# A one-layer language-model tower: LoRA gathers, the last tile's transposes and two final tiles moved in the expert stage, table warm-ups added, and all loops written out

## The edit

The eight LoRA row gathers of the next sequence's first four tiles stand ahead of the expert gathers, no longer in steps 8 to 11. The transposes of the last layernorm tile, its copy to the high part and its low part move from step 1 (0 for the low part) to step 2 (1). Finals 0 and 1 stand in steps 14 and 15 and final 2 behind the loop, where 0, 1 and 2 stood in steps 13, 14 and 15. ACT gets a one-element activation of Sqrt, Exp and Gelu ahead of the stages that use them. Every `Fori` of every engine is a Python `for`, so that the program is written out.

```diff
@@ SP
-            with sp.Fori(0, B) as b:
+            for b in range(B):
...
-                with sp.Fori(0, 2) as gg:
+                for gg in range(2):
...
-                for t in range(3):
+                for t in range(2):
                     store_rows(t)
                 for c in range(4, C_M):
                     load_chunk(b + 1, c, c % 2)
                 z_cols(1)
-                for t in range(3, T):
+                for t in range(2, T):
                     store_rows(t)
@@ Pool
-            with pool.Fori(0, B) as b:
+            for b in range(B):
...
-                gate(y_out[0], (b + 1) * 128)
                 pool.wait_ge(pu_set, 1)
                 pool.tensor_copy(idx_now[:], idx_all[:, :, bass.ds((b + 1) * T, T)]).then_inc(idx_cp, 1)
                 gate(idx_cp, b + 2)
+                for t in range(4):
+                    lora_rows(t)
+                gate(y_out[0], (b + 1) * 128)
...
-                    if 8 <= st < 12:
-                        lora_rows(st - 8)
@@ ACT
+            def table(func, k):
+
+                gate(warmed, k + 1)
+                act.activation(warm[:, 0:1], ones[0:1, 0:1], func).then_inc(warmed, 1)
...
-            with act.Fori(0, B) as b:
+            for b in range(B):
 
                 ln = b * 2
+                table(ACT.Sqrt, b * 3)
...
                 first_hi(b, C_M + 1)
 
+                table(ACT.Exp, b * 3 + 1)
...
                     root(ln, t)
-                gate(op_ps, (b + 1) * NOUT)
+                table(ACT.Gelu, b * 3 + 2)
                 for st in range(NST):
...
-                    if st == 1:
-                        stream_hi(ln, T - 1, 4 + 2 * ((T - 1) % 2))
                     for e in range(2):
...
+                    if st == 0:
+                        gate(op_ps, (b + 1) * NOUT)
                     if st < 2:
                         wide_hi(C_U + 2 + st)
+                    if st == 2:
+                        stream_hi(ln, T - 1, 4 + 2 * ((T - 1) % 2))
@@ DVE
                     tile_stats(ln, t, 1)
+                    tile_mean(ln, t)
+                    tile_var(ln, t)
                     if t == T - 1:
                         stream_lo(ln, t - 1, 4 + 2 * ((t - 1) % 2))
-                    tile_mean(ln, t)
-                    tile_var(ln, t)
...
-                    if st == 0:
+                    if st == 1:
                         stream_lo(b * 2 + 1, T - 1, 4 + 2 * ((T - 1) % 2))
-                    if 12 <= st < 15:
-                        add_final(st - 12)
+                    if 13 <= st < 15:
+                        add_final(st - 13)
...
-                for t in range(3, T):
+                for t in range(2, T):
                     add_final(t)
@@ PE
-            with pe.Fori(0, B) as b:
+            for b in range(B):
...
-                    if st == 1:
+                    if st == 2:
                         turn_stream(b * 2 + 1, T - 1, 4 + 2 * ((T - 1) % 2), 2, y[:, (T - 1) % 2, :])
-                    if st >= 13:
-                        final(st - 13)
+                    if st >= 14:
+                        final(st - 14)
...
-                for t in range(3, T):
+                for t in range(2, T):
                     final(t)
```

More of the change, by code:

```diff
@@ L185, in program @@
         mx = sb("mx", [P, 2, GQ, T, 2])
+        warm = sb("warm", [1, 4])
         negm = sb("negm", [P, 2, 2, MROWS])
@@ L316, in program @@
         stored = [sem(f"stored{x}") for x in range(4)]
+        warmed = sem("warmed")
         gate_pool = sem("gate_pool")
@@ L433, in _ @@
                     sp.dma_start(dst, src).then_inc(trig_in, 16)
-                with sp.Fori(0, 3) as n:
+                for n in range(3):
                     for u in range(2):
@@ L552, in rotated_lo @@
                     pool.tensor_tensor(r_lo[:, hf, :], r_cos[:, hf, :], f32(r_hi[:, hf, :]), ALU.subtract).then_inc(p_lo, 1)
-                with pool.Fori(0, MT // 2 - 1) as mm:
+                for mm in range(MT // 2 - 1):
                     for u in range(2):
@@ L614, in _ @@
                 group(0, 0, first=True)
-                with pool.Fori(0, 3) as gg:
+                for gg in range(3):
                     group(gg * 2 + 1, 1)
@@ L668, in _ @@
             act.sem_inc(gel_set, 2)
+            act.sem_inc(warmed, 1)
             def gate(s, value):
@@ L695, in lora_hi @@
                 act.activation(a_t[t % 2][:, 0, :], ps[:, t % 2, 0:3 * R], ACT.Copy).then_inc(at_hi, 1)
+            def table(func, k):
+                gate(warmed, k + 1)
+                act.activation(warm[:, 0:1], ones[0:1, 0:1], func).then_inc(warmed, 1)
+            act.wait_ge(consts, 7)
             for c in range(C_V):
@@ L726, in rotated_hi @@
                     act.activation(r_hi[:, hf, :], r_cos[:, hf, :], ACT.Copy).then_inc(p_hi, 1)
-                with act.Fori(0, MT // 2 - 1) as mm:
+                for mm in range(MT // 2 - 1):
                     for u in range(2):
@@ L765, in _ @@
                 group(0, first=True)
-                with act.Fori(0, 3) as gg:
+                for gg in range(3):
                     group(gg * 2 + 1)
@@ L916, in _ @@
                 lora_lo(0, t)
-            with dve.Fori(0, B) as b:
+            for b in range(B):
                 lora_lo(b, 2)
@@ L1002, in _ @@
                 gate(trig_in, (b + 1) * 32)
-                with dve.Fori(0, 2) as mm:
+                for mm in range(2):
                     for u in range(2):
@@ L1027, in _ @@
                 group(0, 0, kind="first")
-                with dve.Fori(0, 3) as gg:
+                for gg in range(3):
                     group(gg * 2 + 1, 1)
@@ L1207, in maximum @@
                         nc.tensor.transpose(bank[0:MROWS, 0:P], negm[:, u if x else 1 - u, x, :], ident[:]).then_inc(m_ps, 1)
-                with pe.Fori(0, 2) as mm:
+                for mm in range(2):
                     for u in range(2):
@@ L1306, in _ @@
                 group(0, 0, 0, 0, kind="first")
-                with pe.Fori(0, 3) as gg:
+                for gg in range(3):
                     group(gg * 2 + 1, 1, gg, gg + 1)
```

## The computation

```python
# embedding with three LoRA tables of rank 128
h = weight[x] + sum(2.0 * A[x * m] @ Bm for A, Bm, m in three)
# attention, 32 heads of 32, 8 key/value heads, rotary, causal
h = h + attention(layernorm(h), Wq, Wk, Wv, Wo)
# 16 experts of 64 features, features permuted in and out
t = layernorm(h)[:, perm].reshape(tokens, 16, 64)
t = gelu(einsum('bhd,hdm->bhm', t, up))      # 256 wide
t = einsum('bhm,hmd->bhd', t, down).reshape(tokens, 1024)
h = h + t[:, argsort(perm)]
```

## Baseline

| | before |
|---|---|
| median of 3 runs | 2947.07 us (2943.89 to 2947.53) |
| profiled execution | 2938.71 us, span 2937.0 us |
| mean granted TensorE clock | 0.975 of full speed |
| PE busy | 2710.4 us, 92% |
| DVE, Pool, ACT busy | 1603.2, 1373.4, 1105.1 us |
| PE busy in 652 to 730 us (experts) | 65.99 of 78 us, clock 0.94, DMA 0.77 busy |
| PE busy in 730 to 786 us (to the next sequence) | 41.07 of 56 us, clock 0.88, DMA 0.70 busy |
| instruction queues | q8: 122 packets, 2.00 MB; q14: 128 packets, 1.05 MB |
| Pool's longest idle stretch in front of the experts | 47.78 us, up to 629.58 |

### Profiler output for the unedited kernel

One profiled execution on the slowest core, in us unless ns is written; L12 is line 12 of the kernel. 1 busy time (PEld: TensorE's weight loads), 2 busy tenths in 40 slices (PEclk: granted clock), 3 DMA queues, 4 the chain that ended last, 5 costly groups with the idle time before them and its releaser, 6 DMA issues.

```text
span 2937.0 us, 60711 instructions
## 1 busy us (share of the span) xinstructions
PE 2710.4 (92%) x18414; PEld 1983.1 (68%) x18414; DVE 1603.2 (55%) x3002; ACT 1105.1 (38%) x2141; POOL 1373.4 (47%) x1058
## 2 busy tenths in 40 slices
PE   5999999998799999999979999999988999999997
PEld 5885555694788565578578756657757875565874
DVE  4576777252647666625165667752426566675342
ACT  2214555424222455532421255552332224555232
POOL 5233555626333455653623355564462425556355
PEclk9999999999999999999999999999999999999999
DMA  4142221257533222125744321212673432111367
GB/s 152 67 154 78 57 52 31 88 159 218 178 103 132 65 56 55 29 94 177 227 150 136 121 50 47 51 43 89 196 231 118 149 114 56 43 47 39 104 207 231
DMA packets 195658, 322.74 MB, mean 110 GB/s; under 512 B 20624, under 2 KB 104592, under 8 KB 194896
## 3 DMA queue, kind: packets, MB, share of 16 engines
q1 hardware_dynamic: 172560, 245.49, 28.0%
q0 software_dynamic: 22848, 74.21, 8.1%
HBM read 209.51 MB, written 110.10 MB: 109 GB/s over the span
## 4 chain that ended last, share of the span: by engine, by line
PE 77%; issue 7%; DVE 6%; POOL 3%; ACT 3%; DMA 3%; DVEq 0%; ACTq 0%; POOLq 0%; SPq 0%
PE ps L1177 15%; PE ps L1324 12%; PE ps L1196 10%; PE ps L1237 10%; PE ps L1256 10%; PE ps L1265 5%; PE ps L1354 3%; PE ps L1161 3%; PE ps L1367 3%; PE ps L1201 2%; PE ps L1109 2%; PE ps L1130 2%; ACT work L751 2%; DMA x_hi<-z_dram 1%; PE ps L1275 1%
## 5 line engine op out<-in xcount | busy, mean ns | idle before, releaser
L969 DVE TENSOR_REDUCE mx<-ps 128x1 f32<-128x512 f32 (+3 forms) x1216 | 741.0, 653 | 375.6 <-PE ps L1201 237.9
L751 ACT ACTIVATE work<-ps 128x512 f32<-128x512 f32 (+3 forms) x1536 | 657.0, 497 | 599.5 <-PE ps L1237 512.4
L1237 PE MATMUL ps<-ring,kst 98*128 98x512 f32 (+3 forms) x1536 | 526.1, 385 | 14.2 <-ACT work L751 11.7
L1196 PE MATMUL ps<-kst,ring 96*128 96x512 f32 (+3 forms) x1536 | 497.4, 372 | 9.2 <-DVE mx L969 8.6
L1177 PE MATMUL ps<-x_hi,ring 128*128 128x512 f32 x1280 | 401.9, 395 | 0.0
L1237 PEld LDWEIGHTS ps<-ring,kst 98*128 98x128 f32 x1536 | 276.3, 191 | 159.7 <-ACT work L751 89.2
L569 POOL TENSOR_SCALAR_AFFINE_SELECT work<-work 128x512 f32<-128x512 f32 x256 | 161.7, 634 | 429.0 <-ACT work L751 429.0
L1196 PEld LDWEIGHTS ps<-kst,ring 96*128 96x128 f32 x1536 | 278.3, 191 | 108.8 <-DVE mx L969 36.8
L1256 PE MATMUL ps<-work,vg 128*32 128x512 f32 (+3 forms) x3072 | 300.5, 509 | 50.6 <-POOL work L569 26.3
L579 POOL TENSOR_TENSOR trig<-trig,work 128x1024 f32<-128x1024 f32 x128 | 301.9, 2377 | 14.2 <-ACT work L751 14.2
L1324 PE MATMUL ps<-ring,x_hi 128*128 128x256 f32 x1536 | 284.8, 285 | 2.5 <-DVE h L1041 2.5
(11 more groups left out here) (127 smaller groups left out, 4123.0 us busy)
## 6 DMA issues: line engine op xcount, KB each, us to landing
raw<-chunks_dram SPq DMA_DIRECT2D x118, 512.0 KB, 3.7
ring<-qk_dram SPq DMA_DIRECT2D x192, 256.0 KB, 4.1
qk_dram<-r_hi SPq DMA_DIRECT2D x80, 256.0 KB, 2.0
qk_dram<-attn SPq DMA_DIRECT2D x80, 256.0 KB, 2.7
y_dram<-x_hi SPq DMA_DIRECT2D x32, 512.0 KB, 3.3
y_dram<-x_lo SPq DMA_DIRECT2D x32, 512.0 KB, 6.0
x_hi<-z_dram SPq DMA_DIRECT2D x16, 1024.0 KB, 7.7
out_dram<-h SPq DMA_DIRECT2D x32, 512.0 KB, 5.6
```

Of the source, the lines that this page charges most:

```text
L751: act.activation(work[:, n % 3, j, 0:w], ps[:, S_BANKS[(GQ * n + j) % 3], 0:w], ACT.Exp, scale=SCALE).then_inc(e_set, 1)
L969: v.tensor_reduce(out=mx[:, 1 - u, j:j + heads, qt, kh], in_=bank[:, 0:heads * w].rearrange("p (j n) -> p j n", j=heads), axis=AX_X, op=AL ...
L1196: last = mm_(bank[:, w * j:w * j + w], ring[0:96, 4 * (1 - u) + j0 + j, P * qt:P * qt + P], kst[0:96, 1 - u, H * kh:H * kh + w], start=Tru ...
L1237: mm_(ps[:, S_BANKS[(GQ * n + j) % 3], 0:w], kst[0:98, u, P * kt:P * kt + P], ring[0:98, 4 * u + j, q0:q0 + w], start=True, stop=True).the ...
```

## Timing with the edit

New time over old: 0.9865, so faster.

The changed kernel takes 2904.77 us (median; 2902.54 to 2907.4), the kernel before 2945.48 us beside it: ratio 0.9865, 95% interval 0.9848 to 0.9883, so 40 us faster. The traced execution of the kernel before took 2938.71 us, less than its median, so the two traces differ by only 36.2 us.

The account below looks back on a forecast made before the run. TensorE was taken to bound the kernel; savings of 36, 12, 13 and 8 us in its idle time sum to 69 us, of which 60 were kept: 2887 us predicted, range 2862 to 2920.

Parts of the forecast that it names:

- Bound by TensorE: Whole kernel: TensorE busy 92% of the span, so only its idle time at the expert stage and outer-loop returns can be won.
- Eight gathers, 10 us of Pool's queue: Expert stage: gathers leave Pool's queue ahead of the weight split; stall of about 6 us gone, 9 us per sequence, 36 us.
- held back 9 us for late chunk loads: Expert stage: sum of 69 us cut to 60, as DMA queues are 77% busy and chunk loads may come late.
- 2 for matmuls at half clock: Expert stage, behind the stall: matmuls no longer at half clock, 2 us of the 9 us per sequence.
- 1 for a transpose that no longer precedes the last down-projection: End of the expert stage: a transpose no longer stands before the last down-projection, 1 us of the 9 us per sequence.
- The last tile's copy behind the Gelus: Expert stage, steps 1 and 2: copy moved behind the Gelus, variance taken 1 us earlier; 3 us per sequence, 12 us.
- 4.5 us of issue idle at each return: Outer loop's return: straight-line code removes TensorE's issue idle, about 4.5 us, three times, 13 us.
- Two table loads of 1.28 us hidden at each return: Just behind the outer loop's return: two ScalarE table loads hidden, 2.5 us, three times, 8 us.
- Inner loops: nothing: Inner loops: no issue idle shows on TensorE there, so writing them out was counted as nothing.
- Straight-line programs may be fetched too slowly: Whole program: slower instruction fetch, stalls of 5 us at some twenty points, would give 2985 us; slower had chance 0.06.

## Looking back

### Why the time fell by 40 us, and not by the 60 that were forecast

The main cause of the measured gain is one queue. Pool has eight row gathers less to issue in front of a weight split that ScalarE's Gelus wait for by way of a chunk load. With these gathers alone put back the kernel took 2924.66 us instead of 2904.77 (22 us by the ratios to the kernel before). The second cause is the return of the outer loop: with nothing but the loops written out the kernel before took 2930.63 us, 15 us less. With the loops put back into the changed kernel it took 2910.43 us, 8 us more by the ratios, so the two causes overlap: the written-out loops shorten the returns by 15.7 us alone, and by 11.8 us on top of the rearrangement. The last tile's move, the finals and the table warm-ups together are left with some 3 us, which the runs can't tell from nothing.

Point by point:

- *Bound by TensorE, gains only from its idle time around the experts and at the returns.* Right as to the place of the gains: TensorE's busy time is 2715 us after 2710 before, and the gain is 29.5 us in the expert stages and 10.6 us at the returns.
- *Eight gathers, 10 us of Pool's queue, take away a 6 us stall and 3 us more, 36 us in all.* The mechanism was right, the size was not: with the gathers put back, 22 us were lost. The split of chunk 2 and its load did move up by 11 to 13 us per stage (the moved tile has a part in that, below). But the load was taken at its old length. Issued earlier it runs beside a 2 MB load of scattered rows, and took 8.26 to 10.01 us where it had taken 3.80 to 6.48; 18.4 of 47.9 us went back so. TensorE still waited 3.73 us at this place in the first stage, where it had waited 6.16. What showed the cause is an edit that moves 1 MB of that other load behind the loads of chunks 2 and 3: that of chunk 2 took 4.85 to 6.29 us in the three stages whose chain shows it, and the kernel 2881.59 us. The forecast had held back 9 us for late chunk loads, about half of what they cost. The Trainium skill ("DMA: Bandwidth & Descriptors", section "Issuing engines are not separate DMA queues") says that transfers run on the same 16 DMA engines and interleave, whichever engine issued them; the traces agree that the two loads, both issued by SyncE, share what carries them, 3.97 us for this load without the other one and 8.26 beside it; that it landed just behind the other one in every stage would fit a queue as well, and no run here tells the two apart.
- *Of the 9 us per sequence in that step, 2 for matmuls at half clock and 1 for a transpose that no longer precedes the last down-projection.* Both failed. From the first matmul of step 15 to the end of the stage the four stages take 27.5 us where they took 27.7 before, at a granted clock of 0.61 to 0.73 after 0.64 to 0.70: the wait got shorter, but the slow matmuls behind it stayed. With 1 MB of scattered rows issued later, where the longest of these waits is 1.71 us, the stretch took 19.4 us, at 1.00. And in both kernels one final stands in step 15. What left the loop is a final that TensorE did ahead of a step that waits for ScalarE anyway; its 1.0 us is now paid at the return.
- *The last tile's copy behind the Gelus, 3 us per sequence, 12 us.* This step failed. The waits in steps 1 and 2 did shrink, from 5.8 to 2.6 us per stage, but with the tile put back the kernel took 2903.52 us, the same. Steps 1 and 2 are not where the stage's length is decided: step 15 is, by Pool's queue and the chunk load. Moving the tile lets this load be issued 3.4 us earlier per stage; 1.6 of them go into a longer load, and the 1.8 that are left are lost behind it: TensorE, which gets to step 15 earlier, waits longer there, and runs the rest of the stage at a lower granted clock (27.5 us from step 15 on for the four stages, where it is 19.2 with the tile put back). Terms of one stage were added up though they lie on two paths that meet later.
- *4.5 us of issue idle at each return, 13 us.* Right as a mechanism: 18.3 us of such idle are gone with the loops, come back as 20.1 us with them, and the returns of the kernel before became 15.7 us shorter when only the loops were written out. Short waits of issue, 6.0 us together, came up elsewhere. The Trainium skill ("Runtime: NRT & Kernel Launch", section "Instruction fetch mechanics") says that a taken branch out of the instruction window makes the engine wait for a fetch; the traces show the idle at the outer loop's return and none on TensorE at the inner loops.
- *Two table loads of 1.28 us hidden at each return, 8 us.* Not seen in the sum. In the changed kernel the returns gave 10.6 us in all, where these two points had 21 us. 3 us of the gap are final 2, which now stands there. That leaves some 13.5 us, 2 us less than the written-out loops alone gave, so nothing of the 8 us shows. TensorE arrives earlier at LoRA rows that Pool can gather only when the stores of tiles 2 and 3 have landed (Pool idles 9.36 us for that) and waits 2.6 us for them in the first return. The warm-ups were not tried alone, so their own worth is open. With final 2 back inside the loop Pool's gather did start 3.6 us earlier in the first return, but the returns, with final 2's own 3 us set aside, were no shorter.
- *Inner loops: nothing.* Missed: the four attention stages are 5.0 us longer. It comes with the written-out code, as they are 6.9 us longer with that alone and no longer with the loops back. It is not waiting: 24 short issue waits (13.6 us) appear, but as much goes from the waits for Pool's masks (26.3 us before, 12.8 after), and TensorE's idle time in the four stages is 75 us before and 74 after. What grew is the time at the lower clock. Of these stages TensorE runs 58 us at its lower level, 1.2 GHz, before and 75 us after, and the weighted sums' matmuls that lie outside of such stretches take 489 ns before and 487 after (over all, 509 and 517). Why the written-out code is granted less is open.
- *Straight-line programs may be fetched too slowly.* It did not happen: 3.22 MB against 3.05 MB are fetched, and the time fell. (Twenty stalls of 5 us on top of 2887 us would have made 2987 us, not 2985.)

### What to carry to other kernels

When a queue is relieved and a transfer starts earlier, look up what else is in flight at its new time, and take its length from there; here that cost 18 of 48 us, and moving 1 MB out of the way won another 23 us. Within a stage, find the one chain that sets its end and count only what shortens that chain: a wait of TensorE that is taken away upstream of it just comes back later, and as one longer wait it may cost clock too. When a stage table is cut at instructions, see that the change has not carried work across a cut.

### What was not expected of the hardware

- A 512 KB load takes 4 us or 8 to 10 us, depending on whether 2 MB of another load were issued just ahead of it; with 1 MB ahead it takes 5 to 6 us. Where the other load was still under way, this one landed 1.0 to 2.8 us behind it in both kernels.
- The same 273 matmuls of an expert stage take 66.75 us with a 3.73 us wait in front of step 15 and 63.66 us with one of 1.71 us: the granted clock is 0.95 and 1.00 on average. In both TensorE was busy without a break from 700 us to that wait, at 1.00. In the first the eight matmuls behind the wait run part of the time at the lower level, 1.2 GHz (3.36 us, where at the full 2.4 GHz they take 2.09).
- Written-out code made attention 4 to 11 us longer (1301 us with loops in two kernels, 1305 to 1312 without in six), though every engine runs the same operations. The length of a stage follows the time that TensorE spends at 1.2 GHz in it, with loops or without: 324.1 to 324.8 us with 13.7 us of it, 326.8 to 328.4 us with 20.5. In six of the eight attention stages with loops it is 10 to 14 us; in none of the 24 without is it below 17. TensorE's idle time is 18.0 to 18.9 us in each of the 32.
